# Layer 0's windowed attention, second half: the order of DVE's pieces, and the engine that writes the normalised rows

### What is the reference?

```python
# x: (16, 256, 128) float32; two layers, one after the other
xn = layernorm(x)
s  = windowed_attention(xn, W_qkv, W_out)      # 16 heads of 8, a window of 32 keys
g  = silu(mixture_of_experts(xn, ...))         # 8 experts, top 1
x  = x + s * g
xn = layernorm(x)                              # (x - mean) / sqrt(var + 1e-5), by rows of 128
s  = causal_attention(xn, ...)
g  = silu(coupling_net(xn, ...))               # three cycles
x  = x + s * g
```

### What does the change do?

In the second half's steps DVE does the shift, the gate and the statistics ahead of the transposition of the sums (`divide` part 0), and the transposition of the probabilities ahead of the reciprocal. The normalised rows of chunks 0 to 5 are written by ACT as `scale * x + bias`, four activations a chunk, ahead of the second unit's exponentials in steps 12 to 15 and after step 15 for chunks 4 and 5. Pool makes the bias, minus the mean times the inverse root, with two more small operations a chunk (8 chunks). DVE still writes the rows of chunks 6 and 7. After step 15, gate(6) stands ahead of the last divisions, the statistics of chunk 6 and gate(7) stand one place earlier, and Pool does the product of chunk 7 before the inverse root of chunk 6.

```diff
--- before.py
+++ after.py
@@ -289,6 +289,7 @@
         MV = sb("MV", [P, CHUNKS, CT, 2])
         VE = sb("VE", [P, CHUNKS, CT])
         RS = sb("RS", [P, CHUNKS, CT])
+        NM = sb("NM", [P, CHUNKS, CT])
         GATES = sb("GATES", [P, 4 * CT * D])
         TH, SG = (GATES[:, 2 * CT * D * i:2 * CT * D * (i + 1)].rearrange("p (a t d) -> p a t d", a=2, t=CT) for i in (0, 1))
 
@@ -368,7 +369,7 @@
         zero_filled = sem("zero_filled")
         norm = [{s: sem(f"n{i}_{s}") for s in ("summed", "stats", "shifted", "scale", "turned", "cols") + own}
                 for i, own in enumerate((("half", "logits", "logits_kept"),
-                                         ("weighted", "product", "tanh", "gated", "added", "rows")))]
+                                         ("weighted", "product", "tanh", "gated", "added", "rows", "root", "minus")))]
         route = {s: sem(f"r_{s}") for s in ("vec", "shifted", "exp", "onehot", "counts", "tail", "slots")}
         scattered = sem("scattered")
         gathered = [sem(f"gathered{c}") for c in range(CHUNKS)]
@@ -504,7 +505,14 @@
                 pool.wait_ge(m["stats"], c + 1)
                 pool.tensor_scalar(VE[:, c, :], MV[:, c, :, 1], EPS, None, ALU.add).then_inc(m["shifted"], 1)
                 pool.wait_ge(m["shifted"], c + 1)
-                pool.tensor_tensor(RS[:, c, :], VE[:, c, :], powc[:, :], ALU.pow).then_inc(m["scale"], 1)
+                if i == 0:
+                    pool.tensor_tensor(RS[:, c, :], VE[:, c, :], powc[:, :], ALU.pow).then_inc(m["scale"], 1)
+                else:
+                    pool.tensor_tensor(RS[:, c, :], VE[:, c, :], powc[:, :], ALU.pow).then_inc(m["root"], 1)
+                    pool.tensor_scalar(NM[:, c, :], MV[:, c, :, 0], -1.0, None, ALU.mult).then_inc(m["minus"], 1)
+                    pool.wait_ge(m["root"], c + 1)
+                    pool.wait_ge(m["minus"], c + 1)
+                    pool.tensor_tensor(NM[:, c, :], NM[:, c, :], RS[:, c, :], ALU.mult).then_inc(m["scale"], 1)
 
             for c in range(CHUNKS):
                 inverse_root(0, c)
@@ -574,8 +582,8 @@
             inverse_root(1, 4)
             inverse_root(1, 5)
             add_gated(6)
+            product(7)
             inverse_root(1, 6)
-            product(7)
             add_gated(7)
             inverse_root(1, 7)
 
@@ -1057,6 +1065,14 @@
                                        accum_out=CTX[:, 2 * c + b:2 * c + b + 1])
                 a.then_inc(m["cols"], 1)
 
+            def normalise(c):
+                m = norm[1]
+                act.wait_ge(m["scale"], c + 1)
+                for t in range(CT):
+                    a = act.activation(XN[:, CT * c + t, :], X[:, CT * c + t, :], ACT.Identity,
+                                       bias=NM[:, c, t:t + 1], scale=RS[:, c, t:t + 1])
+                a.then_inc(m["rows"], 1)
+
             def tanh_of(c):
                 act.wait_ge(norm[1]["weighted"], c + 1)
                 act.activation(XN[:, CT * c:CT * c + CT, :], G[:, CT * c:CT * c + CT, :], ACT.Tanh).then_inc(norm[1]["tanh"], 1)
@@ -1129,6 +1145,8 @@
                         keep(n - 2, par)
                     if left:
                         spread(n + 1, 1 - par)
+                    if begin and n >= HALF + 4:
+                        normalise(n - HALF - 4)
                     probs(n, par, 1)
                     if begin and n >= HALF + 1:
                         tanh_of(n - HALF - 1)
@@ -1139,8 +1157,10 @@
                         keep(n - 1, 1 - par)
                     if not left and begin:
                         tanh_of(7)
+                        normalise(4)
                         keep_new(2)
                         keep_new(3)
+                        normalise(5)
                         keep_new(4)
                     if not left:
                         keep(n, par)
@@ -1454,26 +1474,24 @@
                         divide(A, n - 2, par, 3)
                     shift(n, par, 0)
                     largest(n, par, 1)
-                    if age:
-                        divide(A, n - 1, 1 - par, 0)
                     shift(n, par, 1)
-                    if age:
-                        divide(A, n - 1, 1 - par, 1)
-                    turn(n, par, 0)
                     c = n - HALF - 2
                     if begin and c >= 0:
-                        if c >= 2:
-                            normalise(1, c - 2)
                         gate(c)
                         if c >= 1:
                             statistics(1, c - 1)
+                    if age:
+                        divide(A, n - 1, 1 - par, 0)
+                    turn(n, par, 0)
+                    if age:
+                        divide(A, n - 1, 1 - par, 1)
                     if not left:
                         divide(A, n - 1, 1 - par, 2)
                         turn(n, par, 1)
                         divide(A, n - 1, 1 - par, 3)
                     if not left and begin:
                         statistics(1, 5)
-                        normalise(1, 4)
+                        gate(6)
                     if not left:
                         for part in range(4):
                             divide(A, n, par, part)
@@ -1610,12 +1628,9 @@
                         c = first_chunk + h
                         dve.scalar_tensor_tensor(XN[:, CT * c:CT * c + CT, :].rearrange("p t d -> p (t d)"), UT[:, c, :], 1.0,
                                                  U[:, c, :], ALU.add, ALU.mult).then_inc(f["gate"], 1)
-                if (step, p, k, s) == ("load", 0, 0, 1):
-                    normalise(1, 5)
                 if (step, p, k, s) == ("load", 1, 0, 1):
-                    gate(6)
+                    statistics(1, 6)
                 if (step, p, k, s) == ("load", 0, 1, 0):
-                    statistics(1, 6)
                     gate(7)
                 if (step, p, k, s) == ("load", 0, 1, 1):
                     normalise(1, 6)
```

### What did one profiled run look like?

One profiled execution on the slowest core, in us unless ns is written; L12 is line 12 of the kernel. 1 busy time (PEld: TensorE's weight loads), 2 busy tenths in 40 slices (PEclk: granted clock), 3 DMA queues, 4 the chain that ended last, 5 costly groups with the idle time before them and its releaser, 6 DMA issues.

```text
span 627.2 us, 19724 instructions
## 1 busy us (share of the span) xinstructions
PE 511.4 (82%) x8006; PEld 351.2 (56%) x8006; DVE 444.8 (71%) x857; ACT 402.5 (64%) x1157; POOL 246.7 (39%) x258
## 2 busy tenths in 40 slices
PE   3969885789898878656689999679989999999872
PEld 2957664576776666545432223446656665666541
DVE  6688996221111269887779688898999999999980
ACT  1278993324324589754365678697888878887850
POOL 4337710000000078882340000543665666666633
PEclk9989997899999979876687899799999999999987
DMA  9511130034223021100046330000000000000000
GB/s 271 147 53 54 55 92 2 1 91 139 82 78 100 25 52 37 34 20 2 1 101 134 65 83 21 1 2 4 11 11 10 8 17 8 8 8 17 11 10 25
DMA packets 27422, 29.68 MB, mean 47 GB/s; under 512 B 4833, under 2 KB 19170, under 8 KB 27362
## 3 DMA queue, kind: packets, MB, share of 16 engines
q1 hardware_dynamic: 25314, 24.64, 14.9%
q0 software_dynamic: 2048, 4.20, 2.4%
HBM read 12.84 MB, written 9.70 MB: 36 GB/s over the span
## 4 chain that ended last, share of the span: by engine, by line
PE 53%; DVE 27%; issue 10%; ACT 6%; POOL 2%; DMA 1%; DVEq 0%; POOLq 0%; ACTq 0%
PE ps L879 11%; PE ps L952 7%; PE ps L856 7%; DVE MX L1493 5%; DVE BIG L1504 5%; PE ps L944 4%; DVE BIG L1445 4%; PE ps L988 3%; PE ps L764 3%; ACT BIG L1234 3%; PE ps L772 3%; DVE MX L1430 2%; PE ps L717 2%; PE ps L684 2%; PE ps L1006 2%
## 5 line engine op out<-in xcount | busy, mean ns | idle before, releaser
L1172 ACT ACTIVATE PRS<-ps,MX 128x32 f32<-128x32 f32 (+5 forms) x384 | 103.5, 429 | 17.2 <-DVE MX L1493 17.1
L1493 DVE TENSOR_REDUCE MX<-ps 128x4 f32<-128x512 f32 (+7 forms) x128 | 92.1, 738 | 15.6 <-PE ps L862 15.6
L856 PE MATMUL ps<-kz,qy 64*128 64x384 f32 (+7 forms) x512 | 86.3, 450 | 4.8 <-POOL qy L594 2.7
L526 POOL DMA_INDIRECT BIG<-y_rows,SLOT x32 | 30.8, 963 | 145.1 <-DMA y_rows<-GATES 136.4
L879 PE MATMUL ps<-BIG,Vbd 128*32 128x256 f32 (+7 forms) x1024 | 55.4, 294 | 16.8 <-DVE BIG L1504 16.8
L1234 ACT ACTIVATE BIG<-ps,b 128x336 f32<-128x336 f32 x64 | 33.0, 542 | 55.9 <-PE ps L944 54.3
L1556 DVE TENSOR_TENSOR GATES<-ps,b 112x384 f32<-112x384 f32 x16 | 8.9, 558 | 82.7 <-PE ps L952 82.7
L1504 DVE STREAM_TRANSPOSE BIG<-PRS 128x512 f32<-128x512 f32 (+2 forms) x96 | 61.2, 664 | 0.0
L1172 ACT ACTIVATE XNS<-ps,MX 128x256 f32<-128x256 f32 (+1 forms) x128 | 47.6, 518 | 15.7 <-DVE MX L1493 15.7
L856 PEld LDWEIGHTS ps<-kz,qy 64*128 64x128 f32 x512 | 41.7, 191 | 22.3 <-issue 15.0
L879 PE MATMUL ps<-BIG,cf 128*32 128x256 f32 (+7 forms) x1024 | 52.7, 291 | 0.0
(11 more groups left out here) (160 smaller groups left out, 1167.3 us busy)
## 6 DMA issues: line engine op xcount, KB each, us to landing
BIG<-BIG SPq DMA_DIRECT2D x48, 128.0 KB, 2.3
BIG<-in_L_ffn_W_dram SPq DMA_DIRECT2D x16, 256.0 KB, 3.7
xin_rows<-zeros SPq DMA_DIRECT2D x1, 2688.0 KB
BIG<-xin_rows SPq DMA_DIRECT2D x8, 336.0 KB, 4.9
y_rows<-GATES SPq DMA_DIRECT2D x8, 336.0 KB, 2.9
X<-in_L_attn_x_dram SPq DMA_DIRECT2D x4, 512.0 KB, 6.8
out_dram<-OB SPq DMA_DIRECT2D x16, 128.0 KB, 1.8
b<-in_L_ffn_b_dram SPq DMA_DIRECT2D x1, 512.0 KB, 4.7
```

Of the source, the lines that this page charges most:

```text
L856: pe.matmul(both, q, kz[r:r + 64, par, :, 0:kn], start=(at == 0), stop=False, skip_group_check=True, tile_position=(r, 0))
L1172: last = act.activation(PR1[slot][:, to:to + kn], PS[slot][:, i, src:src + kn], ACT.Exp, bias=MX1[:, slot, j, i, g:g + 1])
L1493: a = dve.tensor_reduce(MX1[:, slot, j, :, :], PS[slot][:, :, at:at + 2 * kn].rearrange("p i (g k) -> p i g k", g=2), AX.X, ALU.max, negat ...
```

### How long did it take before?

| what | value |
|---|---|
| median of 3 runs | 626.52 us (625.36 to 629.12) |
| profiled execution | 629.03 us, span 627.2 us, mean granted TensorE clock 0.928 |
| busy share of the span | PE 82%, DVE 71%, ACT 64%, Pool 39% |
| 288 to 301 us (one step of the second half) | DVE 10.26 us, PE 8.10, ACT 4.75, Pool 4.78 of 13.00; granted clock 0.61 |
| 262 to 275 us (an earlier step) | DVE 10.26 us, PE 8.90, ACT 8.10, Pool 10.78 of 13.00; granted clock 0.74 |
| 314 to 337 us (the coupling net's first stretch) | DVE 18.82 us, PE 18.56, ACT 15.31, Pool 7.42 of 23.00; granted clock 0.93 |

### Faster or slower?

New time over old: 0.9709, so faster.

The kernel after takes 608.6 us (median of 4 runs, 606.09 to 609.19), the kernel before, run beside it, 625.94 us: a ratio of 0.9709, with a 95% interval of 0.9661 to 0.9757. Runs over 1.5% above the fastest of the same kernel count as slow and are left out of the ratios; the traced run with the rows alone (625.15 us) is one of them.

What follows compares the result with a forecast made beforehand. The prediction took a ring of DVE and PE, with ACT's added rows, to set each step from 12 on; 5.4 us from three steps, 3.6 from the last and 1.5 at the net's start made 10.5 off 626.5: 616 us, 609 to 622.

Steps and rivals of the forecast that it cites:

- The wait was filled: Steps from 12 on: second shift, gate and statistics, some 2.6 us, fill the 2.7 us DVE idles for PE's sums.
- Pool holds the statistics: Statistics wait for Pool's addition, ending at 259.4 us; step 12's transposition comes near 260.7, so steps 10 to 12 gain nothing.
- The ring of a step: DVE and PE from step 12 on: 12.91 us becomes about 11.1; three steps gain 1.8 us each, 5.4 together.
- ACT's rows as a part of the gain: Rows (1.07 us) leave DVE's part of the ring; ACT writes them in an estimated 1.1 us before the exponentials.
- the net's start: Coupling net's start: may gain 1.5 us from earlier gates of chunks 6 and 7, less the cost of ACT's added rows.
- The last step: Last attention step: nothing is spread, so DVE's 3.6 us comes back nearly whole.
- The sum: Whole kernel: three steps, the last step and the net's start together take 10.5 us off 626.5, giving 616 us.

Runs made afterwards that it cites:

- the rows alone: Kernel before with only the rows of chunks 0 to 5 moved to ACT and the bias made by Pool, DVE and Pool order unchanged: 617.79 us, ratio 0.9846.

### Why was the prediction wrong: a mechanism that held, a first half and a clock that were left out?

**Main cause of the outcome.** The kernel is 2.9% faster because DVE's second shift, gate and statistics moved ahead of the transposition of the sums, into time in which DVE had waited for PE. With the new order of DVE and Pool alone, the moves behind step 15 among it, and the rows left on DVE, the kernel took 609.26 us, a ratio of 0.9713 to the kernel before; the whole change took 608.6 us, 0.9709. Between the traces of the kernel before and after, the span fell by 19.8 us: 3.4 us up to the end of the experts, where the same order acts on the attention's first half, 9.1 us in its second half, 2.5 us in the coupling net's first stretch, and 4.8 us by a higher clock at the net's head, whose cause is not settled.

**The wait was filled, as forecast.** The forecast was that the shift (0.92 us), the gate (0.68) and the statistics (0.86 and about 0.4) would fill the 2.7 us for which DVE idled in each step. The wait is gone from steps 12 to 15 after the change; only the last sums are still waited for (2.23 us). The time from step 12's transposition of the sums to that of the last sums fell from 51.05 to 40.55 us.

**Pool holds the statistics, as forecast, and a little more.** The forecast let steps 10 to 12 gain nothing, since the statistics now wait for Pool's addition. Step 12's transposition even came 1.4 us later after the change, counted from the end of the experts (49.67 against 48.27 us); in step 11 DVE waited 1.17 us for Pool's addition ahead of the statistics. The chain of waits after the change names Pool up to step 13, and then ACT's rows:

```profile
266.90 1.24 POOL X L552
...
268.87 1.05 POOL RS L511
...
270.39 0.21 POOL NM L515
...
270.62 1.65 ACT XN L1072 x4
```

**The ring of a step: near, by offsetting errors.** Forecast was 11.1 us for each of three steps; measured were 11.11, 10.43 and 11.46 us, 33.0 together against 39.4 before, a gain of 6.4 where 5.4 was forecast. The rows on ACT had been estimated at 1.1 us a chunk, from no row that was named, and cost 1.65. The gate had been taken at 0.68 us and took 1.11 and 1.79 us in two of the three steps. The Trainium skill, on the page "ScalarE: Activation LUTs" in the section on what ACT_TABLE_LOAD costs, gives 186 ns and 0.833 ns for each element, 93 ns more for each pointer operand, and an overlap of 93 ns; for 128 elements with a pointer for scale and bias that is an estimate of 1.64 us for four, and the trace agrees with it (1.65 us). Against that, PE's part got shorter: the granted clock of the stretch rose from 0.70 to 0.83, which the forecast had not reckoned with.

**ACT's rows as a part of the gain: wrong in kind.** The forecast counted the rows among the work that leaves DVE's part of the ring, and let ACT give a part of it back. ACT gives all of it back: in three steps DVE waited 1.02 to 1.35 us a step for the exponentials behind those rows, where with the rows on DVE they cost it 1.01 to 1.52 us and no wait. Taken alone, with DVE's old order, the move does help (ratio 0.9846, interval 0.9754 to 0.9939), since DVE's part of the ring then still sets the step: from step 12's transposition of the sums to that of the last sums it took 44.34 us instead of 51.05 us. Once the order has filled the wait, the exponentials end last and nothing is left. At the net's start the move even costs something: DVE's last copies of columns come 111.72 us after the experts' end with it, and 109.65 and 110.07 us in two traces without it. The stretch behind them is 45.55 us instead of 48.76 and 48.27 us, with a fall of the clock that is gone, so that both end alike.

**The last step and the net's start: right, slightly small.** Forecast were 3.6 us in the last step and 1.5 us at the net's start. Measured were 4.1 (7.55 us instead of 11.64 to the last sums) and 2.5 us. With gate(6), the statistics of chunk 6, gate(7) and Pool's product of chunk 7 put back to their old places, and the rest as changed, the time from the experts' end to the kernel's end was 3.2 us longer.

**The step that failed.** The sum counted the second half's steps and the net's start, and put all that lies ahead of them and behind them at nothing. Both sides moved. Ahead of them, the order was taken to change the second half alone, but the first half runs through the same code: its steps got 0.4 us shorter (7.65 us instead of 8.05), and the experts ended 3.4 us earlier. That is the order's work and not chance: the last sums of the first half were transposed at 109.1 to 110.3 us in the five traces with DVE's order of before, the one with the rows on ACT among them, and at 104.0 to 105.9 us in the six with the new order, whether the rows were on DVE or on ACT. The granted clock between 40 and 112 us of the span was nearly alike, 0.91 before and 0.90 after.

Behind them, the rest of the net was taken to shift as a block. Before the change, the granted clock fell to 0.50, the lower of its two levels, at the net's head, and matmul pairs of 1.12 us took 2.08 us for some 11 us; the net from DVE's last copies to its first turns took 50.35 us. After the change the fall is missing and the same stretch takes 45.55 us. The view by stretches of the kernel before and of the kernel after, at like places of the net:

```profile
338.00:350.00 12.00, 12.00 (x21) 3.29 (x22) 7.87 (x17) 4.56 (x10) 0.00 (x0) 0.57 0.56 120
```

```profile
325.00:337.00 12.00, 12.00 (x34) 3.16 (x32) 9.70 (x20) 8.96 (x15) 0.00 (x0) 1.00 0.52 113
```

PE is busy for the whole 12 us in both; at 0.57 it gets 21 matmuls done, at 1.00 it gets 34. The two traces lie 19.8 us apart, 9.3 us more than forecast: 4.8 us are the net's clock, 3.4 us the first half, 1.0 us the net's start, and 0.1 us the attention's second half, which came out as forecast (9.1 us for 9.0, the ring's 1.0 and the last step's 0.5 more being spent on the late step 12). By the medians the forecast fell short by 6.8 us. The fall of the clock is no draw of one trace: it stood in two traces of the kernel before and in two of that kernel with matmuls added, always with 50.4 us; in three traces of the kernel after it was absent, always with 45.6 us. But the kernel before took from 620.0 to 631.66 us over all its runs, with mean granted clocks of 0.946 to 0.923, and its traces are of runs of 629 us; whether the fall stands in its shortest runs is not shown.

**What stays open.** What decides the fall is not settled. PE idled 1.4 us just before it in the kernel before, but with the moves behind step 15 alone put back it idled 1.26 us at that place and the clock stayed at 1.00; with the order alone it idled only 0.46 us in one trace, where the clock fell for some 7 us, and not at all in the other, where it fell for some 4 us. Matmuls added ahead did not close the gap, so that the cause that lies nearest was not put to a clean test. The Trainium skill, on the page "TensorE: Matmul & The Clock Gate" in the section on the HAM clock gate, says that the clock is set by how busy PE has been recently. The attention's last steps bear that out only in part: PE was busy for 31.79 of 51.05 us before and for 27.34 of 40.55 us after, at a granted clock of 0.70 and 0.83, but for 27.55 of 40.96 and 27.54 of 40.58 us with the order alone (0.79 and 0.83), where a shorter fall remained.

### What carries over to other kernels?

Look in the timeline for an engine that idles for one thing while work that does not depend on it stands behind it in its own list: with such moves alone the kernel got 2.9% faster here (609.26 us), and moving work to another engine gave nothing on top (608.6 us), because that engine then ended last. Before a gain is summed up, look for every stage that runs through the edited code: here one list of pieces serves both halves of the attention, and the half that was not counted ended 4.2 us earlier. Before a piece goes to another engine, lay its chain out from the event that releases it: here spreading (1.53 us), rows (1.65) and exponentials (1.67) stood against 3.1 us of DVE's own pieces, and DVE waited 1.02 us. And a change that shifts when PE idles can give or take time in a later stage whose code it leaves alone, through the granted clock; compare matmul durations there before calling the rest of the kernel unmoved.

### What did the runs show of the hardware?

DVE's gate got slower at its new place. Alone it takes 0.65 to 0.71 us; where a multiplication of Pool ran, it took up to 1.79 us. The step with a gate of 1.79 us took 11.46 us, the one before it, with a gate of 0.68 us, 10.43 us. The timeline of Pool after:

```profile
288.75 1.28 POOL L547 TENSOR_TENSOR BIG<-BIG 128x512 f32<-128x512 f32 x1 [1.52 <-ACT BIG L1126]
```

The gate of DVE beside it starts at 288.79 us and ends at 290.58, 0.55 us behind the end of Pool's operation (290.03). At 245.50 us another took 1.62 us, beside a multiplication of Pool that ended at 246.56. The time looks like waiting and not like sharing: the gate ends about its own length after Pool does. The Trainium skill, on the page "SBUF — State Buffer" in the section on who interferes with whom, calls the port pair that DVE shares with GpSimd an exclusive lock, and the trace agrees.

Pool's inverse root by power over 128x4 elements takes 1.04 to 1.43 us, and a plain product of the same size 0.20 us: the bias made by Pool costs little beside it, but its two operations and the waits between them lengthen Pool's list by about 0.7 us a chunk (270.60 against 269.92 us, the end of the bias against that of the power).
